# Experts as pairs of 64-row halves in the column halves of the tensor engine

## The diff under test

The experts' rows are cut into halves of 64 rows, and two halves, which may belong to different experts, form a pair: 83 pairs in place of 115 tiles. In the hidden product and in the result product the rows are now the stationary operand, 64 columns of TensorE for each half, and the weights move; the hidden values come out with rows on partitions, so they are copied by ScalarE and transposed by TensorE before VectorE adds the bias and applies relu. TensorE reads the first half's weights where they lie, by registers; the second half's are copied to fixed buffers by VectorE (W1) and ScalarE (W2). The table becomes three lists: first experts, second experts, start rows; it is built in two passes. Each pair is loaded by two transfers, and still scattered by one indirect one. Most of the b2 work (six of seven shares of four tiles) moves from the end into the gap and between the idle matmuls there, whose counts change.

```diff
-CAP = NPAD + P
+H = P // 2
+CAP = NPAD + H
 ROW = D + 2
-FTILES = (2 * N_TOK + N_EXP * (P - 1)) // P
+HALVES = (2 * N_TOK + N_EXP * (H - 1)) // H
+FPAIRS = -(-HALVES // 2)
 RING = 12
-TURNS = FTILES // RING
-REST = FTILES - TURNS * RING
+TURNS = FPAIRS // RING
+REST = FPAIRS - TURNS * RING
...
+                for c in range(n):
+                    if c % 4 == 0 and not (isinstance(it, int) and it * RING + c == 0):
+                        rows[:] = load_entries(sp, row_regs, it * (2 * RING) + (2 * P + 2 * c), XS_ROWS - H)
+                    wait_scattered(sp, it, c)
+                    for s in range(2):
+                        sp.dma_start(xg[H * s:H * s + H, c, :], xs[ds(rows[2 * (c % 4) + s], H), :])\
+                          .then_inc(xg_s[c], 16)
+            expert_pairs(sp, load_turn)
...
+            def transpose_gates(u, t1=4):
+                pe.wait_ge(cmb_s, min(2 * u + 2, BLOCKS))
+                if u >= 1:
+                    pe.wait_ge(cbc_s, u)
+                for t in range(t1):
+                    last = nc.tensor.transpose(cbp[u][0:N_EXP, P * t:P * t + P], comb[:, 4 * u + t, :], id32[:, :])
+                last.then_inc(cbt_s, 1)
+            def b2_share(u, t1=4):
+                pe.wait_ge(cbc_s, u + 1)
+                if u >= 3:
+                    pe.wait_ge(b2a_s, u - 2)
+                for t in range(t1):
+                    last = mm(b2p[u % 3][:, P * t:P * t + P], combt[:, P * t:P * t + P], b2[:, :],
+                              start=True, stop=True)
+                last.then_inc(b2_s, 1)
+            transpose_gates(0)
+            stay_awake(*idle, 8)
+            transpose_gates(1)
+            b2_share(0)
+            stay_awake(*idle, 4)
+            b2_share(1)
+            transpose_gates(2)
+            stay_awake(*idle, 8)
             for k in range(PAIRS):
                 route_step(BLOCKS - 1, 0, k)
                 if k == 8:
+                    pe.wait_ge(accread_s, BLOCKS)
+                    b2_share(2)
+                    transpose_gates(3)
+                    stay_awake(*idle, 4)
             for n, c in enumerate((csum[:, :], c_all[:, 0, 0, :], c_all[:, 0, 1, :])):
                 last = mm(score[0][:, 0:N_EXP], ones[:, :], c, start=(n == 0), stop=(n == 2))
             last.then_inc(cnt_s, 1)
+            b2_share(3)
+            transpose_gates(4)
+            stay_awake(*idle, 28)
+            for g in range(2):
+                pe.wait_ge(tv_s, g + 1)
+                for c in range(2):
+                    last = mm(score[1][0:1, P * (2 * c + g):P * (2 * c + g) + P], tv[:, g, c:c + 1], id32[:, :],
+                              start=True, stop=True)
+                last.then_inc(tr_s, 1)
+                if g == 0:
+                    stay_awake(*idle, 8)
+            b2_share(4)
+            transpose_gates(5)
+            stay_awake(*idle, 4)
+            b2_share(5)
+            def transpose_pair(it, c):
+                pe.wait_ge(xg_s[c], it * 32 + 32)
                 pe.wait_ge(xt_s, it * RING + (c + 1))
                 nc.tensor.transpose(xtp[c % 2][:, 0:P], xg[:, c, 0:D], id32[:, :]).then_inc(xtp_s, 1)
+            def hidden(it, c, first):
                 pe.wait_ge(xt_s, it * RING + (c + 3))
+                pe.wait_ge(hc_s, it * RING + (c + 1))
+                pe.wait_ge(w1b_s, it * RING + (c + 1))
+                mm(hp[c % 2][0:H, 0:HID], xt[:, c % 2, 0:H], w1_sb[:, ds(first * W1C, HID)],
+                   start=True, stop=True, skip_group_check=True)
+                mm(hp[c % 2][H:P, 0:HID], xt[:, c % 2, H:P], w1b[c % 4],
+                   start=True, stop=True, skip_group_check=True).then_inc(hp_s, 1)
+            def transpose_hidden(it, c):
+                pe.wait_ge(hc_s, it * RING + (c + 3))
+                pe.wait_ge(relu_s, it * RING + (c + 1))
                 for h in range(2):
+                    last = nc.tensor.transpose(htp[c % 2][:, P * h:P * h + P], hc[:, c % 2, h, :], id32[:, :])
+                last.then_inc(htp_s, 1)
+            def results(it, c, first):
+                pe.wait_ge(relu_s, it * RING + (c + 3))
+                pe.wait_ge(w2b_s, it * RING + (c + 1))
                 if c >= 2:
                     pe.wait_ge(ys_s[c - 2], it + 1)
                 elif not isinstance(it, int) or it > 0:
                     pe.wait_ge(ys_s[c - 2 + RING], it)
                 for h in range(2):
+                    mm(yp[c % 2][0:H, 0:D], ht[:, c % 2, h, 0:H], w2_sb[:, ds(first * HID + P * h, P)],
+                       start=(h == 0), stop=(h == 1), skip_group_check=True)
+                    last = mm(yp[c % 2][H:P, 0:D], ht[:, c % 2, h, H:P], w2b[:, c % 4, P * h:P * h + P],
+                              start=(h == 0), stop=(h == 1), skip_group_check=True)
                 last.then_inc(yp_s, 1)
             pe.wait_ge(tab_s, 1)
+            pe.wait_ge(w1_in_s, 128)
             pe.wait_ge(w2_in_s, 7 * 16)
+            expert_regs = entry_registers(pe, "pe_expert", 12)
+            groups = [load_entries(pe, expert_regs[0:4], 0, N_EXP - 1), None, None]
+            def first_of(c):
+                return groups[c // 4 % 3][c % 4]
+            transpose_pair(0, 0)
+            transpose_pair(0, 1)
+            pe.wait_ge(b2a_s, 6)
+            hidden(0, 0, first_of(0))
+            transpose_pair(0, 2)
+            transpose_hidden(0, 0)
+            hidden(0, 1, first_of(1))
+            def pairs_turn(it, n):
+                groups[0] = held_entries(pe, expert_regs[0:4], N_EXP - 1)
                 for c in range(n):
+                    if n == RING or c + 3 < n:
+                        transpose_pair(it + (c + 3) // RING, (c + 3) % RING)
+                    if n == RING or c + 1 < n:
+                        transpose_hidden(it + (c + 1) // RING, (c + 1) % RING)
+                    if n == RING or c + 2 < n:
+                        hidden(it + (c + 2) // RING, (c + 2) % RING, first_of(c + 2))
+                    results(it, c, first_of(c))
+                    if c % 4 == 1 and (n == RING or c + 3 < n):
+                        g = (c + 3) // 4 % 3
+                        groups[g] = load_entries(pe, expert_regs[4 * g:4 * g + 4], it * RING + (c + 3), N_EXP - 1)
+            expert_pairs(pe, pairs_turn)
+            pe.wait_ge(xt_s, FPAIRS + 2)
+            pe.wait_ge(hc_s, FPAIRS + 2)
+            pe.wait_ge(relu_s, FPAIRS + 2)
+            transpose_gates(6, 2)
+            b2_share(6, 2)
...
+            def second_of(c):
+                return entries[c % 4]
+            def pair_in(it, c):
                 act.wait_ge(xtp_s, it * RING + (c + 1))
                 act.wait_ge(hp_s, it * RING + (c + 1))
                 A(xt[:, c % 2, :], xtp[c % 2][:, 0:P], ACT.Copy).then_inc(xt_s, 1)
+            def copy_hidden(it, c):
                 act.wait_ge(hp_s, it * RING + (c + 3))
+                act.wait_ge(htp_s, it * RING + (c + 1))
+                A(hc[:, c % 2, :, :], hp[c % 2][:, 0:HID].rearrange("p (h n) -> p h n", h=2), ACT.Copy)\
+                    .then_inc(hc_s, 1)
+            def pick_w2(it, c, second):
+                if not isinstance(it, int) or it * RING + c >= 4:
+                    act.wait_ge(yp_s, it * RING + (c - 1))
+                A(w2b[:, c % 4, :], w2_sb[:, ds(second * HID, HID)], ACT.Copy).then_inc(w2b_s, 1)
             def result(it, c):
@@ -909,26 +991,30 @@
                 wait_scattered(act, it, c)
                 A(ys[:, c, :], yp[c % 2][:, 0:D], ACT.Copy, scale=xg[:, c, D + 1:ROW]).then_inc(ys_s[c], 1)
+            pick_w2(0, 0, second_of(0))
+            pick_w2(0, 1, second_of(1))
+            pair_in(0, 0)
+            pair_in(0, 1)
+            copy_hidden(0, 0)
+            pair_in(0, 2)
+            copy_hidden(0, 1)
+            def pairs_turn(it, n):
+                entries[:] = held_entries(act, expert_regs, N_EXP - 1)
                 for c in range(n):
+                    if n == RING or c + 3 < n:
+                        pair_in(it + (c + 3) // RING, (c + 3) % RING)
+                    if n == RING or c + 2 < n:
+                        pick_w2(it + (c + 2) // RING, (c + 2) % RING, second_of(c + 2))
+                        if c % 4 == 1 and (n == RING or c + 3 < n):
+                            entries[:] = load_entries(act, expert_regs, it * RING + (P + c + 3), N_EXP - 1)
+                        copy_hidden(it + (c + 2) // RING, (c + 2) % RING)
                     result(it, c)
+            expert_pairs(act, pairs_turn)
+            copy_gates(6, 2)
...
+            for g in range(2):
+                ind, ind2, junk = inds[g]
+                row = srow[:, g:g + 1]
+                link(V.tensor_scalar(ind2, cin[:, :], row, None, ALU.is_gt))
+                link(V.scalar_tensor_tensor(ind, cex[:, :], row, ind2, ALU.is_le, ALU.mult))
+                def pick(col, values):
+                    return V.tensor_tensor_reduce(out=junk, in0=ind, in1=values, scale=1.0, scalar=0.0,
```

(180 more changed lines are left out.)

70 lines of the change are left out of this document (17 added, 53 removed).

## What the kernel has to compute

```python
def ffn(x, Wr, br, W1, b1, W2, b2):          # x: layernorm of the attention's result
    logits = xf @ Wr + br                    # 64 experts
    topk_logits, topk_idx = jax.lax.top_k(logits, 2)
    gates = jax.nn.softmax(topk_logits, axis=1)
    combine = zeros((T, E)).at[arange(T)[:, None], topk_idx].add(gates)
    for e in range(E):
        h = relu(xf @ W1[e] + b1[e])         # 128 -> 256
        y = h @ W2[e] + b2[e]                # 256 -> 128
        out = out + combine[:, e:e + 1] * y
x = x + gnn(layernorm(x), adj, Wq, Wk)
x = x + ffn(layernorm(x), ...)
```

## Where the time went without the edit

| | before |
|---|---|
| median of 3 | 527.93 us |
| the profiled execution's own time, its span | 528.05 us, 526.3 us |
| mean granted TensorE clock | 0.969 |
| TensorE busy | 477.2 us (91%) |
| VectorE busy | 392.2 us (75%) |
| ScalarE busy | 331.7 us (63%) |
| GpSimd busy | 281.4 us (53%) |
| indirect scatters of results | x115, 112.3 us |
| expert products and transposes on TensorE, from, to | 354.3 us, 498.4 us |
| last scatter of results ends | 507.6 us |

### Profiler output for the unedited kernel

The page is one execution under the profiler, slowest core; times in us unless marked ns, Lnnn a source line. Parts: engine busy times, 40 slices in busy tenths (PEclk is TensorE's granted clock), DMA queues, the critical chain, the costliest instruction groups (busy, mean ns, idle before and its releaser), DMA issues.

```text
span 526.3 us, 16704 instructions
## 1 busy us (share of the span) xinstructions
PE 477.2 (91%) x5267; PEld 431.8 (82%) x5268; DVE 392.2 (75%) x1037; ACT 331.7 (63%) x802; POOL 281.4 (53%) x333
## 2 busy tenths in 40 slices
PE   6766999999999999999999999889989999999980
PEld 5443999999999999999999999679888878888850
DVE  4887669999999999999999997745555544555427
ACT  4786676766766667666666666106777666777730
POOL 6885004447264372552734626424777777777740
PEclk8998899999999999999999999998999999999995
DMA  8990885574754836626437175413333333322128
GB/s 340 218 174 0 329 289 211 208 277 156 281 179 191 327 133 249 223 78 258 149 135 251 38 291 245 151 40 79 92 89 89 84 91 87 81 51 51 36 72 319
DMA packets 38867, 87.43 MB, mean 166 GB/s; under 512 B 6623, under 2 KB 30016, under 8 KB 34100
## 3 DMA queue, kind: packets, MB, share of 16 engines
q1 hardware_dynamic: 32980, 79.89, 46.6%
q0 software_dynamic: 5344, 6.91, 4.1%
q10 hardware_dynamic: 512, 0.23, 0.2%
HBM read 74.14 MB, written 16.96 MB: 173 GB/s over the span
## 4 chain that ended last, share of the span: by engine, by line
PE 74%; POOL 7%; DVE 7%; issue 7%; DMA 3%; ACT 1%; POOLq 0%; SPq 0%; DVEq 0%; ACTq 0%
PE score L635 19%; PE acc L653 7%; PE acc L657 7%; PE acc L655 7%; PE score L632 7%; PE acc L750 6%; PE score L762 5%; PE route L762 5%; PE spare L750 3%; PE score L742 3%; PE score L750 2%; POOL w_sb L474 2%; POOL yt L557 1%; DVE x_sb L1220 1%; POOL w_sb L458 1%
## 5 line engine op out<-in xcount | busy, mean ns | idle before, releaser
L635 PE MATMUL score<-big 128*128 (+1 forms) x1014 | 159.2, 275 | 0.0
L861 ACT ACTIVATE p<-score 128x512 f32<-128x512 f32 x169 | 101.0, 598 | 75.5 <-PE score L635 56.8
L557 POOL DMA_INDIRECT yt<-big x115 | 112.3, 976 | 44.6 <-ACT big L910 25.7
L1009 DVE TENSOR_TENSOR plo<-p,phi 128x512 f16<-128x512 f32 x169 | 120.4, 719 | 14.2 <-ACT phi L862 11.6
L653 PE MATMUL acc<-fx,phi 128*128 128x129 f16 x676 | 124.5, 220 | 1.5 <-DVE plo L1009 1.5
L657 PE MATMUL acc<-fx,plo 128*128 128x129 f16 x676 | 124.8, 222 | 0.0
L655 PE MATMUL acc<-fx,phi 128*128 128x128 f16 x676 | 124.3, 220 | 0.0
L862 ACT ACTIVATE phi<-score 128x512 f16<-128x512 f32 x169 | 100.6, 595 | 0.0
L632 PE MATMUL score<-idm,big 128*128 128x128 bf16 x676 | 93.6, 221 | 0.5 <-DVE big L956 0.5
L635 PEld LDWEIGHTS score<-big 128*128 128x128 f16 x1014 | 85.8, 99 | 4.2
L523 POOL DMA_INDIRECT xs<-pay,posi x52 | 66.7, 1282 | 26.7 <-DVE posi L1101 14.6
(11 more groups left out here) (154 smaller groups left out, 827.6 us busy)
## 6 DMA issues: line engine op xcount, KB each, us to landing
big<-adj_in SPq DMA_DIRECT2D x26, 1664.0 KB, 7.3
w_sb<-w_in SPq DMA_DIRECT2D x8, 1032.0 KB, 9.4
big<-xs SPq DMA_DIRECT2D x115, 65.0 KB, 1.8
xs<-padrow SPq DMA_DIRECT2D x1, 4160.0 KB, 32.7
big<-w_in SPq DMA_DIRECT2D x1, 3328.0 KB
w_sb<-yt SPq DMA_DIRECT2D x4, 512.0 KB, 5.0
yt<-big POOLq DMA_INDIRECT x115, 2.2
big<-w_in SPq DMA_DIRECT2D x1, 1664.0 KB
```

What stands on the lines that cost most here:

```text
L557: pool.indirect_dma_start(out=yt[:, :], out_offset=bass.IndirectOffsetOnAxis(ap=xg[:, c, D:D + 1].bitcast(i32), axis=0), in_=ys[:, c, :], ...
L635: last = mm(o, qk[:, a, cols], qk[:, c, ds(b * 256, 256)], start=False, stop=(n == 2 and j == 1), skip_group_check=True)
L861: A(p32[:, r, :], score[r][:, :], ACT.Exp)
L1009: V.tensor_tensor(plo[:, r, :], p32[:, r, :], phi[:, r, :], ALU.subtract).then_inc(lo_s, 1)
```

## Timing with the edit

New time over old: 0.970, so faster.

The changed kernel takes 511.8 us, the median of four runs (510.54 to 514.28), beside 527.87 us of the kernel before (526.99 to 528.26): a ratio of 0.970, 95% interval 0.966 to 0.974. The profiled execution took 511.31 us, its span is 509.5 us beside 526.3 us.

The account below looks back on a forecast made before the run. The prediction took GpSimd's scatters to bound the expert stage before and TensorE after: 528 - 20 (pairs) + 2 (table) - 2 (b2) = about 508 us, with chain waits 511 us, range 489 to 543.

Parts of the forecast that it names:

- GpSimd sets the pace before, and fewer scatters are worth 1.28 us each: Expert stage, ring full: one indirect scatter costs 1.28 us a tile, so 83 need 106 us in place of 147.
- TensorE sets the pace of a pair, at about 1.5 us, because the fp32 halves overlap only in part: Expert stage, TensorE: partial overlap of the column halves, with transposes, gives about 1.55 us a pair.
- Near 488 us if the halves overlap wholly, because GpSimd then stays the pace: Expert stage: with full overlap TensorE needs 1.2 us a pair, GpSimd stays the pace, kernel near 488 us; no separate chance.
- The other side, a kernel of 548 us if the halves don't overlap: Expert stage: without fp32 overlap a pair takes 2.0 to 2.1 us, the stage about 174 us; slower was given 0.27.
- 129 us for the pairs and 4 us of pipeline: Expert stage: 83 pairs at 1.55 us plus some 4 us of pipeline, against 153 us before: 20 us less.
- 2 us for the second pass over the table: Before the first pair: six dependent VectorE operations of up to 0.3 us add about 2 us.
- 2 us saved at the end by moving b2: End of the kernel: second-bias additions, costing 1.7 us among the result additions, leave; the sum counts 2 us less.
- About 3 us for waits between four engines: Expert stage: chain waits between four engines probably eat a few us of the gain, raising about 508 to 511 us.

## Afterwards

### Why the prediction was right, and which step was not

The forecast was 511 us, in 489 to 543, with 0.69 for faster; measured were 511.8 us. The main cause of the outcome is the number of steps against the length of one. The expert stage of the kernel before ran at GpSimd's pace, one indirect scatter every 1.287 us, 115 of them. The pairs need 83, and each step takes 1.573 us. From first to last scatter 146.7 us became 129.0 us. With only the number of tiles cut from 115 to 83, which is enough for this routing and not for any, the old kernel took 486.6 us, 39.6 us less; the slower pace of the pairs gives 23 us of that back.

- **GpSimd sets the pace before, and fewer scatters are worth 1.28 us each:** right. The cut to 83 tiles measured 39.6 / 32 = 1.24 us each over the whole kernel, 1.29 between scatters.
- **TensorE sets the pace of a pair, at about 1.5 us, because the fp32 halves overlap only in part:** the pace was right by luck, for its reason was wrong; this is the step that failed. The forecast lined up the passes as first half, first half, second half, second half, and took 1.5 us of streaming from that. In the trace both halves start together in both passes, so streaming takes 1.19 us. The missing 0.31 us is the price of changing between whole-width transposes and half-width products: with two more changes a pair, and nothing else in TensorE's work different, the pair went from 1.50 to 1.80 us and the kernel, though it read its row table less often, to 532.2 us. That is 0.15 us a change, and a pair has two. Between transposes and products of one width, as in the kernel before, there is no such price: they start 0.11 us apart. The forecast had no such term, and two errors of equal size cancelled. TensorE isn't alone at 1.50 us: the round from a hidden product over ScalarE's copy and the transposes to the next hidden product takes the same, as the last pairs show, where TensorE has one transpose less to do and a pair still takes 1.50 us. The Trainium skill, "TensorEngine Tiling (Array Packing)", section Key Properties, says that changing the tiling mode, not just the tile, drains TensorE, and that different tiles can work in parallel; this case's trace agrees with both as far as it can show them, with 0.15 us for a change and 0.01 us between the starts of the halves.
- **Near 488 us if the halves overlap wholly, because GpSimd then stays the pace:** the condition came true and the result did not. The halves overlap wholly, but with the two changes of width a pair takes TensorE 1.50 us, above GpSimd's 1.28, and the kernel stayed at 511.8 us.
- **The other side, a kernel of 548 us if the halves don't overlap:** the condition was well chosen, the time too low. With both halves put in the same 64 columns a pair took 2.36 us and the kernel 575.4 us; the forecast of 2.0 to 2.1 us left out the same 0.31 us. Without overlap the change would have lost 49 us.
- **129 us for the pairs and 4 us of pipeline:** the pairs took 129.0 us between scatters. The pipeline was mis-sized. From the first transpose to the first scatter it takes 9.3 us, 5.6 before. The transposes of the first five pairs start 1.3 to 3.1 us apart in place of 1.5. The granted clock was 0.70 from 354 to 356 us, 0.50 from 356 to 360 and 0.60 in the next two, that is mostly at 1.2 GHz, after TensorE had been busy for only 0.33 us of the 2 us from 352 to 354, while it waited for the first loads; it was 1.00 before that, and again from 362 us on, after 4 us in which TensorE was busy for 3.9. The kernel before has such a dip as well, but a shorter one: 0.75, 0.50 and 0.89 in the three stretches of 2 us from 356 us on. How much of the 3.7 us the clock made was not measured.
- **2 us for the second pass over the table:** the work is there, the delay is not. From the reciprocal behind the last block the row table took 17.3 us, 15.7 before, so 1.6 us more; but to the first load of expert rows it takes 18.5 us, 18.8 before. Before, the table was early: the first load waited 2.2 us more for the last scatter of rows to land. Now it waits for the table itself, written at 349.0 us, with the load leaving at 350.2 us. The extra work took up that slack. There is none left: when the first reading of the table took longer, with all twelve pairs' rows read at once, the first load came 1.3 us later after the same reciprocal (19.8 us).
- **2 us saved at the end by moving b2:** nearly right. From last scatter to end it is 18.25 us for 19.7; with the b2 work alone put back it is 19.75 us and the kernel takes 513.05 us, which is within the scatter of the 511.8.
- **About 3 us for waits between four engines:** too little. The mean of 1.573 us is 0.02 over the 1.55 of the forecast, 2 us over all pairs, and the filling took 5 us more than the 4 that it had. The mean is 0.07 us over the steady 1.50, about half of it by SyncE, which issues a transfer every 0.65 us and never waits in this stage. With SyncE reading its table a third as often, the mean came to 1.542 us and SyncE's share of the chain that ended last from 21% to 1%; a later start, by a longer first reading and a later attention part, took it back: 511.0 us.

That 511 came so close to 511.8 is in part luck. From the first transpose to the end of the last scatter the change saved 14.0 us (153.3 to 139.3) and not 20; the 3 us set aside for waits, the 2 us for the table that cost nothing, and an attention part that ended 1.7 us earlier in this execution, which is within the scatter of executions, made up for it.

By terms: the first transpose 1.3 us earlier, the filling 3.7 us longer, the scatters 17.7 us shorter, the end 1.5 us shorter, 16.8 us in all. What stays open is the 0.04 us a pair over 1.50 that is not SyncE's, and the split of the longer filling between the clock, SyncE's transfers and the longer way of a pair. Open as well is what a pair would take if the changes of width were cheaper: the round over ScalarE's copy has one of the two in it and so would shrink by less than TensorE's own work; no run here changed that copy.

### What to carry to other kernels

When a stage is bound by a fixed price per step, count the steps first: fewer and fuller steps gain until another engine's price per step reaches the saved share (here 1.29 us could rise by 39% before 83 steps cost what 115 did; it rose by 22%). Matmuls in column halves run side by side also in fp32, but keep those of one width together, since each change of width cost TensorE 0.15 us here; and when steps become longer because they hold more small instructions, look again at the queue that issues the transfers. A serial piece that looks free, like the second pass over the table, may only be using up the slack of another wait.

### What was unexpected of the hardware

- Two fp32 products in different column halves, written one behind the other, start both their passes together: 421.95 and 421.95 us, then 422.21 and 422.22 us. The program holds the whole first product ahead of the second; in the trace the passes alternate.
- With both halves in the same 64 columns the cost was exactly additive: 2.36 - 1.50 = 0.86 us for 0.86 us of streaming.
- A change between whole-width and half-width work cost 0.15 us on TensorE, four times in a pair of 1.80 us; transposes and products of one width start 0.11 us apart.
- SyncE took 0.65 us for each transfer of 32.5 KB with a start row from a register, and 0.86 us more for each reading of eight registers: 166 such transfers fill a stage of 130 us.
